# Attention of layer 1: value sums and heads ahead of the next tile's projections, output product behind the rotated rows

## The chip, the cores and the metric

One core of one Trainium2 chip. The time is device microseconds of one execution; the median of several executions is compared. The engines are TensorE (PE; its weight loads are PEld), VectorE (DVE), ScalarE (ACT), GpSimd (POOL) and SyncE (SP), which issues most transfers.

## The reference

A perceiver of two layers over x (32 sequences of 32 rows, width 512) and a context of 257 rows for each sequence. Each layer adds to x a cross attention, a causal self attention and a mixture of eight experts, each on a layer norm of x. The change lies in layer 1, between its two first parts:

```python
def _L1_xattn_ref(qm, km, vm):
    qkm = jnp.einsum('bqd,bkd->bqk', qm, km) * scale
    out = jnp.einsum('bqk,bkd->bqd', qkm, vm)
    return jax.nn.softmax(out, axis=-1)

def _L1_attn_ref(x, Wq, Wk, Wv, Wo):          # HS = 128, two query heads, one key and value head
    k = apply_rope(x @ Wk.T)
    v = x @ Wv.T
    q = apply_rope(jnp.einsum('btd,hkd->bhtk', x, Wq))
    scores = jnp.einsum('bhtk,bsk->bhts', q, k) * scale
    w = jax.nn.softmax(jnp.where(causal, scores, -jnp.inf), axis=-1)
    out = jnp.einsum('bhts,bsk->bhtk', w, v)
    return out.transpose(0, 2, 1, 3).reshape(B, T, NKV * HS) @ Wo.T

x = x + _L1_xattn_ref(_layernorm(x, axis=-1), ctx_1024, ctx_1024)
x = x + _L1_attn_ref(_layernorm(x, axis=-1), L1_attn_Wq, L1_attn_Wk, L1_attn_Wv, L1_attn_Wo)
x = x + _L1_ffn_ref(_layernorm(x, axis=-1), L1_ffn_router_w, L1_ffn_w1, L1_ffn_w2)
```

## The kernel before

`build` (L2247) runs five phases one after the other: cross attention and self attention of layer 0, the experts of layer 0, `phase_layer1` (L1707), and the experts of layer 1. Only `phase_layer1` is touched. It works on 8 tiles of 128 rows (four sequences each). The way of one tile t through it:

- norm0 (DVE: statistics, then a power on POOL for the reciprocal root, then the scaled row `xn[0]`), four transposes on PE (XT0), a copy `xT0` on ACT;
- LS: scores against the context (PE), copied by ACT (`scores`), the last column split by DVE (`last_score`) and transposed (LT, with a third small transpose of `lsl`), LO: the linear output (PE);
- `feature_max` (DVE), `feature_exp` (ACT), `feature_softmax` (DVE: adds it to x and takes the statistics of the second norm), `normed(1)` (DVE, `xn[1]`);
- XT1: four transposes (PE), `xh` (ACT, the high part), `low_x` (DVE, the low part), QKV: twelve 128x512 products (PE);
- `rotate` (DVE, L1896, which also copied the values v out of the bank at L1908), RT: three transposes (PE), `rT` (ACT), SC: the heads' scores (PE), `softmax` (DVE, L1910: mask and maximum), `exps` (ACT);
- PTT: two transposes (PE), `pT` (ACT), PV: the value sums (PE, `sums`), `heads` (DVE, L1918: makes `o`), OT: two transposes (PE, `heads_T`), `oh` (ACT), `low_o` (DVE), WO: the output product, six 128x512 products (PE, `out`), `add_output` (DVE, L1926);
- variance 2 and `normed(2)` (DVE with POOL), ROWST: four transposes (PE), `rowsT` (ACT), LG: eight products for the routing logits (PE), a copy of them (DVE).

The four engines run one program each, in a loop over PERIODS (L1767), j = -1 to 7. In period j they hold four tiles at different stages: the first norm of tile j+2, the cross attention of tile j, the projections and scores of tile j-1, the value sums to the output product of tile j-2, and the third norm of tile j-3. The routing transposes and logits of the first three tiles are in periods 3 to 5 (EARLY), those of the rest behind the loop. Here "period j" is the stretch between one start of `softmax`'s first instruction (L1912) and the next one, the first of them that of period j-1's end. What remains behind period 7 is written out by hand for each engine ("the tail", TAIL at L1764).

The order inside a period is written by hand, once per engine: DVE's at L1935 to L1962, ACT's at L2031 to L2056, PE's at L2194 to L2222. An engine works strictly in its own order, and waits there by counts of semaphores. PSUM is eight banks in one tensor `R` (all of them are called `l_R` in rows). BANK (L1758) gives each use its bank, ORDER (L1760) the order in which PE uses them in a period, and from both the counts are made that `open_bank`, `wait_made` and `wait_read` wait for. So a bank's next product waits until the earlier content has been read. PE's order in a period before is that of ORDER. SP loads the context of tile t+3 when LS and LO of tile t are made (L1806).

In the rows, PE's transposes of all kinds carry L2086 and are told apart by their input: `l_xn` (XT0, XT1), `l_sm` (PTT), `l_r` (RT), `l_o` (OT), `rows` (ROWST). L2100 and L2103 are the split products (QKV with `l_wqkv`, WO with `l_wo`), L2121 LS, L2138 and L2143 LO, L2161 SC, L2173 PV, L2092 LG. ACT's L2000 and L2004 are its copies.

Of the kernel before, what the change touches and what calls it, by code (L numbers as in the profile page):

```python
# [27 lines left out]
P = 128  # L28
# [1678 lines left out]
def phase_layer1(nc, core, inputs):  # L1707
# [6 lines left out]
    with ExitStack() as ctx:  # L1714
# [43 lines left out]
        BANK = {"LS": 0, "XT1": 1, "PTT": 2, "LT": 3, "XT0": 4, "QKV": 6, "PV": 2, "LO": 7, "OT": 1,  # L1758
                "RT": 3, "SC": 4, "WO": 6}
        ORDER = (("LS", 0), ("XT1", 1), ("PTT", 2), ("XT0", -1), ("LT", 0), ("QKV", 1), ("ROWST", 3), ("PV", 2), ("LO", 0),  # L1760
                 ("OT", 2), ("RT", 1), ("LG", 3), ("WO", 2), ("SC", 1))

        EARLY = 3
        TAIL = (("XT1", 7), ("PTT", 6), ("ROWST", 3), ("QKV", 7), ("PV", 6), ("LG", 3), ("RT", 7), ("OT", 6), ("ROWST", 4),  # L1764
                ("SC", 7), ("WO", 6), ("LG", 4), ("PTT", 7), ("ROWST", 5), ("PV", 7), ("LG", 5), ("OT", 7), ("WO", 7),
                ("ROWST", 6), ("LG", 6), ("ROWST", 7), ("LG", 7))
# [78 lines left out]
        def _(dve):  # L1845
# [50 lines left out]
            def rotate(t):  # L1896
# [11 lines left out]
                dve.tensor_copy(v[t % 2][:], bank("QKV", t)[:, W3:W3 + HS]).then_inc(free[place["QKV", t][0]], 1)  # L1908
# [26 lines left out]
            for j in PERIODS:  # L1935
# [4 lines left out]
                if is_tile(j - 1):  # L1940
                    low_x(j - 1)
                if is_tile(j - 3):
                    variance(2, j - 3)
                    normed(2, j - 3, core.rows[:, j - 3, :])
                if is_tile(j + 2):
                    norm0(j + 2)
                if is_tile(j - 1):
                    rotate(j - 1)
                if is_tile(j - 2):
                    heads(j - 2)  # L1950
                if is_tile(j):
                    feature_max(j)
                if is_tile(j - 2):
                    low_o(j - 2)
# [9 lines left out]
            low_x(7)  # L1964
            variance(2, 5)
            normed(2, 5, core.rows[:, 5, :])
            rotate(7)
            heads(6)
            logits(3)
            low_o(6)  # L1970
            softmax(7)
            add_output(6)
            variance(2, 6)
            normed(2, 6, core.rows[:, 6, :])
            logits(4)
            heads(7)
            logits(5)
            low_o(7)
            add_output(7)
            variance(2, 7)  # L1980
            normed(2, 7, core.rows[:, 7, :])
            logits(6)
# [14 lines left out]
        def _(act):  # L1997
# [32 lines left out]

            for j in PERIODS:  # L2031
                if is_tile(j):
                    scores(j)
                if is_tile(j - 1):
# [3 lines left out]
                if is_tile(j + 1):  # L2038
                    copy("XT0", j + 1, flat(xT0[:]), D)
# [10 lines left out]
                if is_tile(j - 2):  # L2050
                    high("OT", j - 2, flat(oh[:]), 2 * P, oh_ready)
                if is_tile(j):
                    feature_exp(j)
                if is_tile(j - 1):
                    copy("RT", j - 1, flat(rT[:]), W3)
# [3 lines left out]
            rows_T(3)  # L2059
# [261 lines left out]
```

## Time and profile before

| what | us |
|---|---|
| median of 3 runs | 1858.52 (1856.36 to 1867.75) |
| the profiled execution, its own time | 1858.11 |
| its span in the trace | 1856.3 |
| PE busy in the span | 1724.9 (93%) |
| DVE busy in the span | 969.1 (52%) |
| ACT busy in the span | 642.1 (35%) |

The span is what the trace covers, and what lies around it is 1.8 us. Times in rows are from the span's start. The phase of the change begins near 1108 us and ends near 1263 us. A row of a timeline gives start, duration, engine, line, operation, output from input, shape and count; in square brackets how long the engine had been idle before it, and who released it. In a window's row, the number after POOL's is the clock that TensorE was granted, as a share of 2.4 GHz.

### The profile page before, as it was taken

How to read it: one execution, taken by the hardware profiler on the slowest of the kernel's cores; microseconds unless marked ns; L12 is line 12 of the kernel's file. 1: busy time of each engine (PE TensorE's matmuls, PEld its weight loads, DVE VectorE, ACT ScalarE, POOL GpSimd, SP SyncE). 2: the span in 40 equal slices, each digit the busy share in tenths (PEclk: the TensorE clock that was granted, in tenths of full speed). 3: DMA queues.
4: the chain of work that ended last, by engine and by line, in shares of the span. 5: the costliest groups of instructions: out<-in, count | busy, mean ns of one | idle time of the engine just before them, and what ended most of it. 6: DMA issues, size and time to landing. Idle time of an engine off the chain costs nothing. (4 is left out here: it accounts for less than half of the span.)

```text
span 1856.3 us, 39153 instructions
## 1 busy us (share of the span) xinstructions
PE 1724.9 (93%) x15100; PEld 1359.1 (73%) x15101; DVE 969.1 (52%) x1588; ACT 642.1 (35%) x1343; POOL 519.0 (28%) x401
## 2 busy tenths in 40 slices
PE   6999999999987999779999986885999999999998
PEld 5777777777755788558888764564888888888886
DVE  2444444344445777457547515777263874748801
ACT  2333333333333111134555433332333333333332
POOL 1111111111102110025655532101443443333432
PEclk9999999999997999779999998996999999999999
DMA  7301111111003000056556729606343663645513
GB/s 255 98 24 46 45 45 34 45 34 34 23 1 129 9 15 15 21 199 181 160 150 190 250 76 399 247 24 210 97 136 105 198 194 100 193 125 187 175 23 102
DMA packets 115867, 213.24 MB, mean 115 GB/s; under 512 B 9128, under 2 KB 30248, under 8 KB 115776
## 3 DMA queue, kind: packets, MB, share of 16 engines
q1 hardware_dynamic: 105760, 188.34, 29.7%
q0 software_dynamic: 10016, 23.60, 6.2%
q8 instruction: 68, 1.11, 0.2%
q14 instruction: 23, 0.19, 0.0%
HBM read 189.03 MB, written 22.87 MB: 114 GB/s over the span
## 5 line engine op out<-in xcount | busy, mean ns | idle before, releaser
L1514 POOL TENSOR_TENSOR x_hl<-rows,x_hh 128x512 fp32r<-128x512 f32 x138 | 192.2, 1393 | 262.8 <-ACT x_hh L1556 261.8
L1653 PE MATMUL x_YP<-x_w2l,x_hh 128*128 128x512 f32 x552 | 228.7, 414 | 1.4 <-DVE x_w2l L1444 0.6
L1623 PE MATMUL x_HP<-x_w1l,x_xh 128*128 128x512 f32 x552 | 222.9, 404 | 1.6 <-ACT x_xh L1531 0.8
L1624 PE MATMUL x_HP<-x_w1h,x_xh 128*128 128x512 f32 x552 | 218.3, 395 | 0.0
L1654 PE MATMUL x_YP<-x_w2h,x_hh 128*128 128x512 f32 x552 | 216.8, 393 | 0.0
L1442 DVE CAST x_w1h<-x_stage 128x1024 fp32r<-128x1024 f32 x88 | 99.7, 1133 | 223.8 <-PE x_HP L1628 221.6
L1541 ACT ACTIVATE rows<-x_HP 128x512 f32<-128x512 f32 x138 | 82.7, 600 | 373.3 <-PE x_HP L1628 372.5
L298 POOL TENSOR_TENSOR c_ctxl<-c_raw,c_ctxh 128x1024 fp32r<-128x1024 f32 x30 | 71.2, 2375 | 387.1 <-ACT c_ctxh L454 387.1
L1628 PE MATMUL x_HP<-x_w1h,x_xl 128*128 128x512 f32 x552 | 149.5, 393 | 0.0
L1657 PE MATMUL x_YP<-x_w2h,x_hl 128*128 128x512 f32 x552 | 148.5, 391 | 0.0
L476 ACT ACTIVATE c_sm<-c_sm,c_nmax 128x257 f32<-128x257 f32 x128 | 64.1, 503 | 208.9 <-DVE c_nmax L405 208.9
L1444 DVE TENSOR_TENSOR x_w1l<-x_stage,x_w1h 128x1024 fp32r<-128x1024 f32 x96 | 127.7, 1336 | 6.6
L1442 DVE CAST x_w2h<-x_stage 128x1024 fp32r<-128x1024 f32 x96 | 111.0, 1156 | 36.7 <-PE x_YP L1657 36.4
L1444 DVE TENSOR_TENSOR x_w2l<-x_stage,x_w2h 128x1024 fp32r<-128x1024 f32 x96 | 125.1, 1303 | 7.5 <-issue 0.4
L1499 POOL TENSOR_TENSOR x_xl<-rows,x_xh 128x512 fp32r<-128x512 f32 x46 | 69.8, 1518 | 196.6 <-ACT x_xh L1531 187.1
L1623 PEld LDWEIGHTS x_HP<-x_w1l,x_xh 128*128 128x128 f32 x552 | 105.5, 191 | 23.2 <-DVE x_w1l L1444 2.4
L1628 PEld LDWEIGHTS x_HP<-x_w1h,x_xl 128*128 128x128 f32 x552 | 104.8, 190 | 22.7
L1624 PEld LDWEIGHTS x_HP<-x_w1h,x_xh 128*128 128x128 f32 x552 | 105.7, 191 | 21.0
L1657 PEld LDWEIGHTS x_YP<-x_w2h,x_hl 128*128 128x128 f32 x552 | 103.6, 188 | 23.4
L103 PE MATMUL c_KV<-c_ctxl,c_wkh 128*128 128x512 f32 x256 | 107.8, 421 | 13.1 <-DVE c_ctxl L362 13.1
L1653 PEld LDWEIGHTS x_YP<-x_w2l,x_hh 128*128 128x128 f32 x552 | 104.0, 188 | 20.1 <-issue 1.2
L1654 PEld LDWEIGHTS x_YP<-x_w2h,x_hh 128*128 128x128 f32 x552 | 104.1, 189 | 18.4
(393 smaller groups left out, 3298.2 us busy)
## 6 DMA issues: line engine op xcount, KB each, us to landing
x_stage<-in_w SPq DMA_DIRECT2D x192, 512.0 KB, 4.0
l_ctxT<-in_ctxT SPq DMA_DIRECT2D x32, 516.0 KB, 11.2
c_raw<-in_ctxT SPq DMA_DIRECT2D x32, 512.0 KB, 3.8
l_ctxn<-in_ctx SPq DMA_DIRECT2D x32, 512.0 KB, 7.5
c_maskt<-in_mask SPq DMA_DIRECT2D x8, 514.0 KB, 4.4
rows_out<-rows SPq DMA_DIRECT2D x16, 256.0 KB, 2.0
sums<-x SPq DMA_DIRECT2D x2, 2048.0 KB, 12.5
x<-sums SPq DMA_DIRECT2D x16, 256.0 KB, 4.5
```

What stands on the lines that cost most here:

```text
L103: pe.matmul(out, x_high, w_low, start=first, stop=False)
L298: pool.tensor_tensor(ctxl[:, slot, :, e, :], raw[:, r], ctxh[:, slot, :, e, :].bitcast(F32), ALU.subtract).then_inc(ctx_split, 1)
L1442: dve.tensor_copy(high, stage[:, q % RING])
L1444: dve.tensor_tensor(low, stage[:, q % RING], high.bitcast(F32), ALU.subtract).then_inc(split, 1)
L1514: pool.tensor_tensor(hl[:, 4 * c:4 * c + 4, :].rearrange("p k n -> p (k n)"), g[c % 2], hh[:, 4 * c:4 * c + 4, :].rearrange("p k n -> p (k ...
L1541: act.activation(h[c % 2], HP[:, c % 2, :], ACT.Copy).then_inc(h_copied, 1)
L1623: pe.matmul(HP[:, c % 2, :], xh[:, k, :], w1l[:, k, cols], start=(k == 0), stop=False)
L1624: pe.matmul(HP[:, c % 2, :], xh[:, k, :], w1h[:, k, cols], start=False, stop=False)
L1628: op = pe.matmul(HP[:, c % 2, :], xl[:, k, :], w1h[:, k, cols], start=False, stop=(k == K - 1))
L1653: pe.matmul(YP[:, 0, :], hh[:, k, :], w2l[:, k, :], start=(k == 0), stop=False)
L1654: pe.matmul(YP[:, 0, :], hh[:, k, :], w2h[:, k, :], start=False, stop=False)
L1657: op = pe.matmul(YP[:, 0, :], hl[:, k, :], w2h[:, k, :], start=False, stop=(k == NF - 1))
```

## The change

On all three engines the order of a period is written anew, and BANK, ORDER and TAIL with it. On PE, XT0 of tile j+1 comes right behind LS of tile j; PV of tile j-2 comes ahead of QKV of tile j-1, OT of tile j-2 ahead of LO of tile j, and WO of tile j-2 behind RT of tile j-1 and ahead of the routing logits. DVE does `heads` right behind `low_x`, `low_o` and `feature_max` right behind `rotate`, and norm0 of tile j+2 behind them. ACT copies `xT0` first, `rT` ahead of the exponential, and it now also copies v out of the QKV bank (`values`), with a wait for the rotation; DVE no longer does. XT0 moves from the bank of SC to that of LO. Behind the loop the orders are changed in the same sense.

```diff
--- before.py
+++ after.py
@@ -1755,15 +1755,15 @@
         w_high, w_low, xh_ready, oh_ready, last_split = (sem(a) for a in ("w_high", "w_low", "xh_ready", "oh_ready", "last_split"))
 
 
-        BANK = {"LS": 0, "XT1": 1, "PTT": 2, "LT": 3, "XT0": 4, "QKV": 6, "PV": 2, "LO": 7, "OT": 1,
-                "RT": 3, "SC": 4, "WO": 6}
-        ORDER = (("LS", 0), ("XT1", 1), ("PTT", 2), ("XT0", -1), ("LT", 0), ("QKV", 1), ("ROWST", 3), ("PV", 2), ("LO", 0),
-                 ("OT", 2), ("RT", 1), ("LG", 3), ("WO", 2), ("SC", 1))
+        BANK = {"LS": 0, "XT0": 7, "XT1": 1, "PTT": 2, "LT": 3, "PV": 2, "QKV": 6, "OT": 1, "LO": 7,
+                "RT": 3, "WO": 6, "SC": 4}
+        ORDER = (("LS", 0), ("XT0", -1), ("XT1", 1), ("PTT", 2), ("LT", 0), ("PV", 2), ("QKV", 1), ("ROWST", 3), ("OT", 2),
+                 ("LO", 0), ("RT", 1), ("WO", 2), ("LG", 3), ("SC", 1))
 
         EARLY = 3
-        TAIL = (("XT1", 7), ("PTT", 6), ("ROWST", 3), ("QKV", 7), ("PV", 6), ("LG", 3), ("RT", 7), ("OT", 6), ("ROWST", 4),
-                ("SC", 7), ("WO", 6), ("LG", 4), ("PTT", 7), ("ROWST", 5), ("PV", 7), ("LG", 5), ("OT", 7), ("WO", 7),
-                ("ROWST", 6), ("LG", 6), ("ROWST", 7), ("LG", 7))
+        TAIL = (("XT1", 7), ("PTT", 6), ("ROWST", 3), ("PV", 6), ("QKV", 7), ("OT", 6), ("LG", 3), ("RT", 7), ("WO", 6),
+                ("ROWST", 4), ("SC", 7), ("LG", 4), ("ROWST", 5), ("PTT", 7), ("LG", 5), ("PV", 7), ("ROWST", 6), ("OT", 7),
+                ("LG", 6), ("WO", 7), ("ROWST", 7), ("LG", 7))
         PERIODS = range(-1, T)
         place, counts = {}, [0] * 8
         uses = [(name, j - lag) for j in PERIODS for name, lag in ORDER
@@ -1905,7 +1905,6 @@
                                       wide("sin")[:, :, :, c].to_broadcast([P, 3, HS // 2]), ALU.mult)
                 dve.drain()
                 dve.tensor_tensor(r[:], t1[:], t2[:], ALU.add).then_inc(r_made, 1)
-                dve.tensor_copy(v[t % 2][:], bank("QKV", t)[:, W3:W3 + HS]).then_inc(free[place["QKV", t][0]], 1)
 
             def softmax(t):
                 wait_made(dve, "SC", t)
@@ -1939,19 +1938,19 @@
                     last_score(j)
                 if is_tile(j - 1):
                     low_x(j - 1)
+                if is_tile(j - 2):
+                    heads(j - 2)
                 if is_tile(j - 3):
                     variance(2, j - 3)
                     normed(2, j - 3, core.rows[:, j - 3, :])
+                if is_tile(j - 1):
+                    rotate(j - 1)
+                if is_tile(j - 2):
+                    low_o(j - 2)
+                if is_tile(j):
+                    feature_max(j)
                 if is_tile(j + 2):
                     norm0(j + 2)
-                if is_tile(j - 1):
-                    rotate(j - 1)
-                if is_tile(j - 2):
-                    heads(j - 2)
-                if is_tile(j):
-                    feature_max(j)
-                if is_tile(j - 2):
-                    low_o(j - 2)
                 if is_tile(j):
                     feature_softmax(j)
                 if 0 <= j - 3 < EARLY:
@@ -1962,24 +1961,24 @@
                     normed(1, j, xn[1][:])
             add_output(5)
             low_x(7)
+            heads(6)
             variance(2, 5)
             normed(2, 5, core.rows[:, 5, :])
             rotate(7)
-            heads(6)
+            low_o(6)
             logits(3)
-            low_o(6)
             softmax(7)
             add_output(6)
+            logits(4)
             variance(2, 6)
             normed(2, 6, core.rows[:, 6, :])
-            logits(4)
+            logits(5)
             heads(7)
-            logits(5)
             low_o(7)
+            logits(6)
             add_output(7)
             variance(2, 7)
             normed(2, 7, core.rows[:, 7, :])
-            logits(6)
             logits(7)
             wide8 = lambda a: a[:].unsqueeze(2).to_broadcast([P, T, E])
             dve.drain()
@@ -2028,15 +2027,19 @@
             def rows_T(t):
                 copy("ROWST", t, flat(rowsT[:]), D)
 
+            def values(t):
+                act.wait_ge(r_made, t + 1)
+                act.activation(v[t % 2][:], bank("QKV", t)[:, W3:W3 + HS], ACT.Copy).then_inc(free[place["QKV", t][0]], 1)
+
             for j in PERIODS:
                 if is_tile(j):
                     scores(j)
+                if is_tile(j + 1):
+                    copy("XT0", j + 1, flat(xT0[:]), D)
                 if is_tile(j - 1):
                     high("XT1", j - 1, flat(xh[:]), D, xh_ready)
                 if is_tile(j - 2):
                     copy("PTT", j - 2, flat(pT[:]), 2 * P)
-                if is_tile(j + 1):
-                    copy("XT0", j + 1, flat(xT0[:]), D)
                 if is_tile(j):
                     scores_T(j)
                 if j == -1:
@@ -2049,22 +2052,26 @@
                     rows_T(j - 3)
                 if is_tile(j - 2):
                     high("OT", j - 2, flat(oh[:]), 2 * P, oh_ready)
+                if is_tile(j - 1):
+                    values(j - 1)
+                if is_tile(j - 1):
+                    copy("RT", j - 1, flat(rT[:]), W3)
                 if is_tile(j):
                     feature_exp(j)
                 if is_tile(j - 1):
-                    copy("RT", j - 1, flat(rT[:]), W3)
                     exps(j - 1)
             high("XT1", 7, flat(xh[:]), D, xh_ready)
             copy("PTT", 6, flat(pT[:]), 2 * P)
             rows_T(3)
+            high("OT", 6, flat(oh[:]), 2 * P, oh_ready)
+            values(7)
             copy("RT", 7, flat(rT[:]), W3)
-            high("OT", 6, flat(oh[:]), 2 * P, oh_ready)
             rows_T(4)
             exps(7)
+            rows_T(5)
             copy("PTT", 7, flat(pT[:]), 2 * P)
-            rows_T(5)
+            rows_T(6)
             high("OT", 7, flat(oh[:]), 2 * P, oh_ready)
-            rows_T(6)
             rows_T(7)
             act.wait_ge(lshift, 1)
             act.activation(lg[:], lg[:], ACT.Exp).then_inc(lexp, 1)
@@ -2194,52 +2201,52 @@
             for j in PERIODS:
                 if is_tile(j):
                     scores(j)
+                if is_tile(j + 1):
+                    x_T(0, j + 1)
                 if is_tile(j - 1):
                     x_T(1, j - 1)
                 if is_tile(j - 2):
                     exps_T(j - 2)
-                if is_tile(j + 1):
-                    x_T(0, j + 1)
                 if is_tile(j):
                     scores_T(j)
+                if is_tile(j - 2):
+                    sums(j - 2)
                 if is_tile(j - 1):
                     qkv(j - 1)
                 if 0 <= j - 3 < EARLY:
                     rows_T(j - 3)
                 if is_tile(j - 2):
-                    sums(j - 2)
+                    heads_T(j - 2)
                 if is_tile(j):
                     linear(j)
+                if is_tile(j - 1):
+                    rotated_T(j - 1)
                 if is_tile(j - 2):
-                    heads_T(j - 2)
-                if is_tile(j - 1):
-                    rotated_T(j - 1)
+                    out(j - 2)
                 if 0 <= j - 3 < EARLY:
                     logits(j - 3)
-                if is_tile(j - 2):
-                    out(j - 2)
                 if is_tile(j - 1):
                     head_scores(j - 1)
             x_T(1, 7)
             exps_T(6)
             rows_T(3)
+            sums(6)
             qkv(7)
-            sums(6)
+            heads_T(6)
             logits(3)
             rotated_T(7)
-            heads_T(6)
+            out(6)
             rows_T(4)
             head_scores(7)
-            out(6)
             logits(4)
+            rows_T(5)
             exps_T(7)
-            rows_T(5)
+            logits(5)
             sums(7)
-            logits(5)
+            rows_T(6)
             heads_T(7)
+            logits(6)
             out(7)
-            rows_T(6)
-            logits(6)
             rows_T(7)
             logits(7)
```

## Rows read from the trace of the kernel before

**Rows 1.** Windows, all engines: periods 2, 3 to 5, 6, 7, rest; after PEclk: DMA share, GB/s

```profile
1147.97:1160.64 12.67, 11.87 (x97) 7.74 (x93) 9.49 (x29) 4.61 (x14) 1.10 (x2) 1.00 1.04 401
1160.64:1208.89 48.25, 42.06 (x315) 28.78 (x307) 34.79 (x100) 15.62 (x45) 4.93 (x9) 0.93 0.64 234
1208.89:1221.61 12.72, 12.27 (x109) 8.02 (x101) 10.09 (x30) 4.61 (x14) 1.10 (x2) 1.00 0.06 22
1221.61:1234.29 12.68, 10.96 (x81) 6.75 (x70) 10.08 (x30) 4.12 (x13) 1.10 (x2) 1.00 0.05 21
1234.29:1262.67 28.38, 21.36 (x111) 17.51 (x111) 14.72 (x43) 7.41 (x20) 2.19 (x4) 0.76 0.08 29
```

**Rows 2.** Waits, 1110 to 1264 us: us in total, times, longest

```profile
PE l_R L2086 <- DVE l_o L1923: 6.1, 5, 1.8
...
DVE l_sm L1912 <- PE l_R L2161: 2.0, 2, 1.2
```

**Rows 3.** Timeline of PE, period 5: start us, us, engine, line

```profile
1205.07 0.44 PE L2086 MATMUL l_R<-table,l_o 128*128 128x128 f32 x2 [1.77 <-DVE l_o L1923]
```

**Rows 4.** Timeline of PE, period 6

```profile
1212.26 0.47 PE L2100 MATMUL l_R<-l_wqkvl,l_xh 128*128 128x512 f32 x1
...
1215.10 0.61 PE L2173 MATMUL l_R<-l_v,l_pT 128*128 128x128 f32 x4
1215.46 0.47 PE L2138 MATMUL l_R<-l_ctxl,l_lastT 96*128 96x512 f32 x1
1215.87 1.92 PE L2143 MATMUL l_R<-l_ctxn,l_lT 128*32 128x512 f32 x16
1217.85 0.44 PE L2086 MATMUL l_R<-table,l_o 128*128 128x128 f32 x2
1218.12 0.49 PE L2086 MATMUL l_R<-table,l_r 128*128 128x128 f32 x3
```

**Rows 5.** Timeline of DVE, period 6

```profile
1208.89 0.42 DVE L1912 SCALAR_TENSOR_TENSOR l_sm<-l_R,table 128x256 f32<-128x256 f32 x1
...
1212.80 0.69 DVE L1848 BATCH_NORM_STATS2 l_stats<-x 128x6 f32<-128x512 f32 x1
...
1214.64 0.55 DVE L1856 TENSOR_SCALAR rows<-x,l_mv,l_rstd 128x512 f32<-128x512 f32 x1 [0.67 <-POOL l_rstd L1823]
...
1217.86 0.69 DVE L1887 TENSOR_REDUCE l_fm<-l_R 128x1 f32<-128x512 f32 x1
...
1219.44 0.16 DVE L1891 RECIPROCAL l_fi<-l_fs 128x1 f32<-128x1 f32 x1 [0.28 <-ACTq L2018]
```

**Rows 6.** Timeline of ACT, period 6

```profile
1211.12 0.59 ACT L2004 ACTIVATE l_xh<-l_R 128x512 fp32r<-128x512 f32 x1
1211.60 0.39 ACT L2000 ACTIVATE l_pT<-l_R 128x256 f32<-128x256 f32 x1
...
1218.61 0.68 ACT L2017 ACTIVATE l_ex<-l_R,l_fm 128x512 f32<-128x512 f32 x1
...
1219.49 0.49 ACT L2000 ACTIVATE l_rT<-l_R 128x384 f32<-128x384 f32 x1
```

**Rows 7.** Timeline of DVE, period 2

```profile
1151.86 0.70 DVE L1848 BATCH_NORM_STATS2 l_stats<-x 128x6 f32<-128x512 f32 x1
...
1154.33 0.56 DVE L1901 TENSOR_TENSOR l_t<-l_R,table 128x384 f32<-128x384 f32 x1
```

**Rows 8.** Timeline of DVE, the first norm behind the weight splits

```profile
1130.87 0.55 DVE L1856 TENSOR_SCALAR l_xn<-x,l_mv,l_rstd 128x512 f32<-128x512 f32 x1 [9.03 <-POOL l_rstd L1823]
```

**Rows 9.** Timeline of PE, the last output product and the last logits

```profile
1250.46 0.80 PE L2100 MATMUL l_R<-l_wol,l_oh 128*128 128x512 f32 x1 [0.47 <-ACT l_oh L2004]
...
1258.89 1.85 PE L2092 MATMUL l_R<-l_rw,l_rowsT 128*128 128x8 f32 x8 [0.78 <-ACT l_rowsT L2000]
```

**Rows 10.** Windows of 1 us, granted clock behind the idle of periods 3 and 5

```profile
1174.00:1175.00 1.00, 1.00 (x3) 0.81 (x4) 0.85 (x3) 0.42 (x1) 0.00 (x0) 0.50 1.00 381
1206.00:1207.00 1.00, 1.00 (x8) 0.95 (x8) 0.64 (x3) 0.89 (x3) 0.00 (x0) 1.00 0.00 0
```

More of the change, by code:

```diff
@@ L1944, in _ @@
                     normed(2, j - 3, core.rows[:, j - 3, :])
-                if is_tile(j + 2):
-                    norm0(j + 2)
                 if is_tile(j - 1):
@@ L1949, in _ @@
                 if is_tile(j - 2):
-                    heads(j - 2)
+                    low_o(j - 2)
                 if is_tile(j):
                     feature_max(j)
-                if is_tile(j - 2):
-                    low_o(j - 2)
+                if is_tile(j + 2):
+                    norm0(j + 2)
                 if is_tile(j):
```

## The prediction

> **What bounds the kernel now.** I read the page first, for the whole: a span of 1856.3 us, TensorE (PE) busy for 93% of it, and a chain of waits that ends last made almost only of the two expert phases. The change touches neither. So I asked for the stretch of the phase that it does touch, layer 1's attention (about 1108 to 1263 us of the span), by windows cut at one fixed place, the start of VectorE's (DVE) masking of the scores (L1912), one window per period of the loop. [rows 1] shows four things. Period 2 takes 12.67 us. Periods 3, 4 and 5 (those that hold a next tile's first norm, a finished tile's norm and the routing transposes at once) take 48.25 us together. Periods 6 and 7 take 12.72 and 12.68, and everything behind them 28.38. PE is busy 11.87 of 12.67, 42.06 of 48.25 and 12.27 of 12.72 us: high, but its granted clock is 1.00 in some windows and 0.93 or 0.76 in others.
>
> Then the waits. [rows 2] names two that the change is about: PE's transposes of the heads wait for `l_o` five times, 6.1 us in all, and the masking waits for PE twice, 2.0 us. The timeline of period 5 shows one of the first kind, 1.77 us [rows 3]; those of periods 3 and 4 are its like, the other two are short. That wait exists because DVE makes `o` behind norm0, rotation and the copy of v.
>
> The question is whether PE or the loop through DVE and ScalarE (ACT) closes a period. Period 7 has four transposes fewer on PE than period 6 and PE busy for 10.96 us instead of 12.27, yet it is no shorter [rows 1]; and the masking has no wait for PE in front of it [rows 5]. So DVE and ACT with their turns on PE close a period, and PE has more than 1 us to spare. I therefore follow that loop through the new order, and not PE's sum.
>
> **Periods 6 and 7, the plain case.** All offsets are from the masking at 1208.89. Before: QKV starts at 3.37, the linear output LO ends at 1215.87 + 1.92, offset 8.90, `feature_max` starts at 8.97, `feature_exp` at 9.72, the reciprocal at 10.55, the next masking at 12.72 [rows 1, 4, 5, 6]. From reciprocal to next masking it is 2.17.
> After: ACT's copy of xT0 now stands ahead of xh and pT. It takes one slot of a 128x512 copy, 0.48 (1211.12 to 1211.60) [rows 6], so xh ends near 3.30 and pT runs 3.19 to 3.58. The value sums (PV) now stand ahead of QKV and need pT: they start at 3.61 and take 0.36 (1215.10 to 1215.46). QKV starts at 3.97, 0.60 late. It takes 2.84 (1212.26 to 1215.10), the two head transposes 0.27 (1217.85 to 1218.12), LO 2.33 (1215.46 to 1217.79) [rows 4]: LO ends at 9.41, 0.51 late. `feature_max` takes 0.69 [rows 5] and is no longer what the exponential waits for. In ACT's queue the copy of the rotated rows now stands ahead of it. The transposes (0.49) run 9.45 to 9.94 [rows 4], their copy (0.49) follows [rows 6] and the exponential starts at about 10.42, 0.7 late. Its 0.83 to the reciprocal (1218.61 to 1219.44) [rows 5, 6] and the 2.17 give 13.42: period 6 costs 0.70 more. Period 7 has no x transposes of a next tile, so no xT0 copy is in the way and pT is on time: 0.24 less, +0.5.
>
> **Period 2.** It has norm0 of tile 4 but no finished tile. Before, that norm lies between `low_x` and the rotation, stats at 1151.86 and rotation at 1154.33, 2.47 us [rows 7], all of it beside PE's QKV. After, it stands behind `feature_max` and ahead of `feature_softmax`, with no PE work to wait for: nothing hides it. The 0.69 and a 0.08 gap of `feature_max`, then 2.47, put the reciprocal at 9.45 + 3.24 = 12.69 and the masking at 14.86, against 12.67: +2.2. DVE idles instead between `low_x` (done near 4.0) and the end of QKV near 7.0. This is the cover that the change takes away.
>
> **Periods 3 to 5.** Here the finished tile's norm stays ahead of the rotation. `o` is made at once behind PV: PV's result at 3.61 + 0.61 = 4.22, `o` done at 4.66 (0.42 for 128x256, as the masking [rows 5]); stats from 4.74, rows 1.84 later at 6.58 (1212.80 to 1214.64), done at 7.13 [rows 5]. PE finished QKV at 6.81 and waits 0.35 for them; their four transposes take about 0.5 (an estimate from 0.27 for two), then 0.27 and LO's 2.33 end at 10.3. The 1.77 wait on `o` is gone, and DVE now idles about 1.1 us for LO, since rotation and `low_o` end near 9.2. `feature_max`, norm0 and `feature_softmax` as in period 2, with 0.07 for the logits copy: next masking at 10.33 + 3.24 + 2.24 = 15.8. Three times that is 47.4 against 48.25 [rows 1]: -0.85. The 1.77 us of PE, three times, come back almost wholly as DVE's exposed norm.
>
> **Start.** Norm0 of tile 2 waits 9.03 us for GpSimd (busy splitting weights), and `feature_max` of tile 0 stands behind it [rows 8]. Moved ahead, `feature_max`, its exponential and most of what follows it lie inside that wait: -1.5 (0.69, and the 0.8 of the exponential). Period 1 then has its QKV earlier, but pays norm0 of tile 3 uncovered, an estimated +1.2. Together -0.3; bounds -2.5 and +1.
>
> **The copy of v** leaves DVE (some 0.2 us of its queue) and goes to ACT behind the wait for the rotation. Behind it in ACT's queue is only the rotated rows' copy, which waits for PE until LO is through; nothing is lost. Bounds -0.2 and +0.3 a period (a 128x256 copy takes 0.39 there [rows 6]). The new bank places (xT0 with LO, xT0 no longer with the scores) add waits on copies done over 1 us before. SyncE's loads hang on LS and LO of tiles three ahead, which land many us early; no row of PE shows a wait for them.
>
> **Tail.** Tile 7's rotation is some 0.65 late as above, tile 6's output product now stands ahead of tile 7's scores, and the masking of tile 7 comes at about 11.2 instead of 9.7 behind the last window's start. Of that only about 1 us reaches `o` of tile 7, since before it waited for the finished tile's norm in DVE's queue. Then the logits of tile 6 stand ahead of the last output product: 1.85 us for eight such matmuls at the lower clock, as the last group has it; the product itself starts at 1250.46 now, offset 16.17 [rows 9]. I get about 18.4 for its start, +2.2; with the upper clock +0.3. The 12.21 us from its start to the window's end (1262.67) stay [rows 1, 9].
>
> **Sum:** -0.3 + 2.2 - 0.85 + 0.7 + 0.5 + 2.2 = +4.4.
>
> **Clock.** After the idle of that kind in period 3 the granted clock read 0.50 at 1174, 1.2 instead of 2.4 GHz; behind the same idle of period 5, at 1206, it read 1.00 [rows 3, 10]. The 2.0 us that masking waited for PE [rows 2] are its price before, in two of seven periods, and my sum for periods 3 to 5 has none. In the new order PE has idle stretches of 1.1 to 2.0 us behind xT0's transposes, waiting for `xn1`, in every period. Each half-speed stretch costs at most what two did, 2.0 us, and at least nothing; I take two at 1.2: +2.4.
> The Trainium skill (TensorE: Matmul & The Clock Gate, "A second HAM failure mode: psum-queue depth-cycling") says that small idles between groups of matmuls can make the clock swing between its two levels and that the loss is in the re-warming. The trace agrees that such idles sometimes, not always, bring 0.50. The sum without this rule would be the +4.4 above.
>
> The profiled execution took 1858.11 us for its span of 1856.3, 0.4 below the median of the runs, 1858.52. 1858.1 + 4.4 + 2.4 = 1864.9, and I say **1865**.
>
> **Rivals.**
> (a) PE closes the periods, and its waits go without return. For it: PE is the busiest engine in every window. Against it: the masking follows DVE's queue. It would give three waits of 1.77 (-5.3), the 2.0 of masking, and 1.5 at the start: 1858.1 - 8.8 = 1849.
> (b) The lower clock takes hold. One mechanism: PE stands still behind xT0's transposes until DVE has made `xn1`, and QKV and LO behind that run at 1.2 GHz. It decides once this happens in most periods. Each stretch costs up to 2.0; seven of them in place of my 2.4 give +11.6: 1874, and 1880 if the start and tail join. For it: the idle in each period; against: period 5 kept its clock behind its 1.77 us [rows 10].
> (c) Nothing to be seen: my moved norm is hidden by something that I overlook and the tail is at the upper clock; +4.4 shrinks by 2.2 and 1.9: 1858 to 1859.
>
> **How the numbers follow.** Forecast 0.55, own range 1861 to 1870; (a) 0.14; (b) 0.17; (c) 0.14. The range of 8 in 10 takes (c) and most of (b), and leaves out most of (a): 1855 to 1875. One per cent is 18.6 us, about what a measurement of this kernel can tell from no change. The whole phase is some 155 us, so faster by that needs a ninth of it: 0.01. Slower by that is only the far end of (b): 0.05. Within 1%: 0.94.
>
> **What would show it.** Windows cut at the masking: period 2 near 14.9, 3 to 5 near 15.8 each, 6 and 7 near 13.4 and 13.2, the rest near 30.6. No wait of PE on `l_o` over 0.5; new waits of DVE for PE at `feature_max` (about 1 us in periods 3 to 5) and at the rotation in period 2 (2 to 3 us); PE waiting on `l_xn` in each period. Norm0's stats right behind `feature_max`. I am wrong if period 2 stays near 12.7 (a cover that I missed), or if 3 to 5 fall below 14.5 (PE was the bound), or if the granted clock is below 0.85 in most windows.

## The result and the profile after

The median of 7 runs is 1875.34 us (1871.0 to 1878.87) against 1860.51 us of 7 runs of the kernel before: a ratio of 1.007, 95% interval 1.0056 to 1.0083. The forecast was 1865, 6.5 over the 1858.52 then known, with a range to 1875. The measured median lies 0.3 us above that range's end; 2.0 us of its distance from the forecast are that the kernel before read 1860.51 over more runs, and the ratio put on 1858.52 gives 1871.5. So the change costs about twice what I had forecast, some 13 us by the ratio (14.8 between the medians) for 6.5, and still less than one per cent.

The profiled execution has a span of 1870.7 us, 14.4 more than [rows 1]'s. Not all of that is the change. The phase's first statistics start at 1115.03 us here and at 1111.26 us in the trace of before, behind the same code; over the twelve kernels profiled in this case that start lay between 1111.3 and 1116.8 us. So 3.8 us of the 14.4 come from ahead of the phase and 10.8 from within it; what follows the phase took 0.2 less. These are the windows of the changed kernel, cut at the masking as those of [rows 1] (L1912 is L1911 now): periods 2, 3, 4, 5, 6, 7, and the rest.

```profile
1151.09:1167.77 16.68, 14.66 (x93) 9.97 (x93) 9.18 (x27) 4.88 (x15) 1.09 (x2) 0.80 1.03 395
1167.77:1183.68 15.91, 13.49 (x105) 9.00 (x105) 11.44 (x33) 5.37 (x16) 1.64 (x3) 1.00 0.74 276
1183.68:1199.53 15.85, 13.76 (x108) 8.96 (x106) 11.44 (x35) 5.38 (x16) 1.64 (x3) 1.00 0.73 270
1199.53:1216.70 17.17, 15.31 (x108) 10.33 (x105) 11.52 (x34) 5.38 (x16) 1.83 (x4) 0.90 0.26 85
1216.70:1231.57 14.87, 12.82 (x89) 8.51 (x89) 9.89 (x27) 4.88 (x15) 0.90 (x2) 0.89 0.05 19
1231.57:1244.59 13.02, 9.81 (x65) 6.30 (x57) 9.70 (x29) 4.40 (x14) 1.10 (x2) 1.00 0.05 20
1244.59:1277.23 32.64, 23.00 (x111) 18.75 (x111) 14.48 (x42) 7.47 (x21) 2.19 (x4) 0.70 0.07 25
```

The first stretch, from the first statistics to the first masking, went from 36.71 to 36.06 us. Side by side, in us (forecast: the row of before and my steps, without the clock's term; "filled" is an experiment below):

| stretch | before | forecast | after | filled |
|---|---|---|---|---|
| first | 36.71 | 36.4 | 36.06 | 35.30 |
| period 2 | 12.67 | 14.86 | 16.68 | 14.80 |
| periods 3 to 5 | 48.25 | 47.4 | 48.93 | 47.88 |
| period 6 | 12.72 | 13.42 | 14.87 | 13.36 |
| period 7 | 12.68 | 13.2 | 13.02 | 12.99 |
| rest | 28.38 | 30.6 | 32.64 | 32.78 |
| all | 151.41 | 155.9 | 162.20 | 157.11 |

The 48.25 of the kernel before are themselves not at one clock. Its periods 3, 4 and 5, one by one:

```profile
1160.64:1177.40 16.76, 14.10 (x101) 9.77 (x93) 11.62 (x34) 5.21 (x15) 2.19 (x4) 0.90 0.99 369
1177.40:1193.41 16.01, 14.25 (x109) 9.81 (x112) 11.64 (x34) 5.21 (x15) 1.65 (x3) 0.92 0.69 241
1193.41:1208.89 15.48, 13.71 (x113) 9.20 (x117) 11.54 (x33) 5.20 (x15) 1.09 (x2) 0.98 0.23 82
```

Below, a "half-speed stretch" is some microseconds in a row at a granted clock near 0.50. Periods 3 and 4 hold one each; period 5, at 15.48 and 0.98, is taken as the undisturbed one.

The waits of the changed kernel show who stands still now. The wait of PE for `l_o` of [rows 2] is no longer among its thirty longest.

```profile
PE l_R L2093 <- DVE l_xn L1856: 26.9, 10, 6.2
...
DVE l_t L1901 <- PE l_R L2110: 9.4, 5, 3.6
...
DVE l_fm L1887 <- PE l_R L2150: 7.3, 8, 3.4
```

PE waits for `xn1` (and at the start `xn0`) for 26.9 us in ten places (19.5 us in six before), and DVE waits for PE at the rotation for 9.4 us in five places and at `feature_max` for 7.3 in eight, where it had waited for less than one in all. Period 2 on DVE:

```profile
1160.12 0.56 DVE L1901 TENSOR_TENSOR l_t<-l_R,table 128x384 f32<-128x384 f32 x1 [3.64 <-PE l_R L2110]
...
1162.46 0.69 DVE L1887 TENSOR_REDUCE l_fm<-l_R 128x1 f32<-128x512 f32 x1 [0.29 <-PE l_R L2150]
1163.24 0.69 DVE L1848 BATCH_NORM_STATS2 l_stats<-x 128x6 f32<-128x512 f32 x1
...
1165.16 0.55 DVE L1856 TENSOR_SCALAR l_xn<-x,l_mv,l_rstd 128x512 f32<-128x512 f32 x1 [0.73 <-POOL l_rstd L1823]
1165.62 0.16 DVE L1891 RECIPROCAL l_fi<-l_fs 128x1 f32<-128x1 f32 x1
...
1167.77 0.41 DVE L1911 SCALAR_TENSOR_TENSOR l_sm<-l_R,table 128x256 f32<-128x256 f32 x1
```

The rotation waits 3.64 us for the projections (2.26 in the filled kernel, whose projections are at full speed), in the place where norm0 lay before [rows 7]. The norm's statistics start at 1163.24, right behind `feature_max`, and the reciprocal of `feature_softmax` waits behind them until 1165.62, 3.16 us behind the start of `feature_max`, though ScalarE had ended the exponential that it needs at 1164.06. On PE the same period reads:

```profile
1152.52 1.11 PE L2093 MATMUL l_R<-table,l_xn 128*128 128x128 f32 x4 [2.57 <-DVE l_xn L1856]
...
1155.61 0.77 PE L2107 MATMUL l_R<-l_wqkvl,l_xh 128*128 128x512 f32 x1
...
1159.00 1.08 PE L2110 MATMUL l_R<-l_wqkvh,l_xl 128*128 128x512 f32 x4
```

PE stood still for 2.57 us behind the transposes of XT0. Then eight products took 3.39 us from 1155.61 to 1159.00, where eight such take about 1.9 at the upper clock. The window's granted clock is 0.80, and 1.00 in periods 3, 4 and 7.

### The profile page after: what moved, and what is told of

Its sections match the earlier page's. It is cut to its first block and busy times, and to the rows that moved or that the text cites. A ratio compares the mean times of both kernels' runs of the same rounds, so it can differ in the third digit from the quotient of the medians.

```text
span 1870.7 us, 39152 instructions
## 1 busy us (share of the span) xinstructions
PE 1732.0 (93%) x15100; PEld 1364.4 (73%) x15101; DVE 967.0 (52%) x1580; ACT 643.5 (34%) x1351; POOL 517.7 (28%) x401
## 5 line engine op out<-in xcount | busy, mean ns | idle before, releaser
L1442 DVE CAST x_w2h<-x_stage 128x1024 fp32r<-128x1024 f32 x96 | 110.4, 1150 | 36.9 <-PE x_YP L1657 36.4
L103 PE MATMUL c_KV<-c_ctxl,c_wkh 128*128 128x512 f32 x256 | 108.3, 423 | 13.1 <-DVE c_ctxl L362 13.1
```

Of the source, the lines that this page charges most:

```text
L103: pe.matmul(out, x_high, w_low, start=first, stop=False)
L1442: dve.tensor_copy(high, stage[:, q % RING])
```

## The experiments

The labels e1 to e11 name the kernels of this section. Each is compared with the kernel before on the same chip. Ratios have 95% intervals; windows are from the masking as above, out of one profile each.

**The norm's place.** In the changed kernel, norm0 back ahead of the rotation (e1):

```diff
+                if is_tile(j + 2):
+                    norm0(j + 2)
                 if is_tile(j - 1):
                     rotate(j - 1)
...
-                if is_tile(j + 2):
-                    norm0(j + 2)
```

> The changed kernel, with norm0 of the tile after next put back ahead of the rotation on VectorE; all else as changed. Theory (the moved norm lost its cover): the window of period 2 falls from 16.7 us to about 13.4 at full clock (up to 15.2 with a half-speed stretch), periods 3 to 5 from 15.9 at full clock to about 15.4, the first stretch gives up the 1.5 us of the early feature_max and wins 2.2 in period 1. In all about 3.5 us less than the changed kernel, so still some 7 to 8 above the kernel before. Rival (the order of value sums and heads is what costs, the norm's place is free): period 2 keeps its 14.9 at full clock and the sum is unchanged.

1868.22 us, ratio 1.0022 (1.001 to 1.0033). Period 2 read 14.91 at a granted clock of 0.89, periods 3 to 5 15.71, 15.64 and 15.94, period 6 13.32 at 1.00, and period 7 14.57 at 0.88 (13.02 in the changed kernel). Period 2 alone doesn't decide: with a half-speed stretch of 1.0 to 1.9 us in it (the prices found below) it would be 13.0 to 13.9 at full clock, an estimate, near the theory's 13.4. Periods 3 and 4 fell by 0.2 rather than 0.5. The first stretch rose from 36.06 to 37.92, where I had it fall by 0.7: a miss. In all the phase of this profile is 1.5 us shorter than the changed kernel's, for 3.5 expected, and that profile is of the slowest of the twelve runs. The sign is the theory's, the size is not shown here.

And the other way round, in the kernel before, norm0 alone moved (e5):

```diff
-                if is_tile(j + 2):
-                    norm0(j + 2)
                 if is_tile(j - 1):
                     rotate(j - 1)
...
                     low_o(j - 2)
+                if is_tile(j + 2):
+                    norm0(j + 2)
                 if is_tile(j):
                     feature_softmax(j)
```

> The kernel before, with one edit of the change alone: norm0 of the tile after next behind low_o and ahead of feature_softmax on VectorE. Theory (the norm's cover lies ahead of the rotation): period 2 rises from 12.67 us to about 14.9, periods 3 to 5 by 0.5 each over 15.5 at full clock, periods 6 and 7 stay at 12.7; the first stretch gains up to 1.5 from the early feature_max and loses 1 to 2 in period 1. In all 3 to 4 us over the kernel before. Rival (the cover is not what costs; value sums ahead of the projections do): period 2 stays within 0.5 us of 12.67.

1864.8 us, ratio 1.0018 (1.0005 to 1.003). Its windows of periods 2, 4 and 6:

```profile
1149.70:1164.56 14.86, 13.06 (x105) 7.94 (x97) 9.39 (x29) 4.61 (x14) 1.10 (x2) 0.97 1.04 398
...
1180.40:1195.86 15.46, 13.15 (x105) 8.96 (x105) 11.64 (x36) 5.32 (x15) 1.64 (x3) 1.00 0.78 267
...
1212.33:1225.03 12.70, 10.81 (x77) 7.36 (x81) 10.08 (x31) 4.61 (x14) 1.10 (x2) 1.00 0.06 23
```

Period 2 rises from 12.67 to 14.86, by 2.19 us, while the value sums and heads stay where they were: the rival is out. Period 6, which has no norm0, stays. Period 4 is not 0.5 us dearer but even with period 5 of before (15.48), and period 3, at full clock too, has 15.84; period 5 had a half-speed stretch (16.47 at 0.90). Where a finished tile's norm stays ahead of the rotation, moving the other one costs little.

**The clock.** In the changed kernel, work that nobody needs was put into PE's idle stretch behind XT0 (e6, the "filled" kernel of the table):

```diff
                 if is_tile(j + 1):
                     x_T(0, j + 1)
                 if is_tile(j - 1):
+                    for _ in range(12):
+                        pe.transpose(R[:, 3, 384:512], tab("ident"), tab("ident"))
                     x_T(1, j - 1)
```

> The changed kernel, with twelve added transposes of the identity (into a bank that nobody holds at that time, read by nobody) on TensorE between XT0 and XT1 of each period, in its idle stretch; they add 1.3 us of work in a wait of 1.1 to 2.0 us. Theory (idle in that place brings the half-speed stretches): the granted clock stays near 1.00 in periods 2 to 7, so that periods 2, 5 and 6 read 14.9, 15.9 and 13.5 us instead of 16.7, 17.2 and 14.9; about 4.5 us less in all, plus 1.4 at the tail if its stretch in the projections of tile 7 goes too. Rival (the clock falls for another reason): as many windows at 0.50 as in the changed kernel and no gain, or up to 0.3 us more per period where the wait is shorter than the added work.

1868.22 us, ratio 1.0037 (1.0024 to 1.0051). Its windows of periods 2 to 7:

```profile
1149.42:1164.22 14.80, 12.93 (x102) 8.53 (x101) 9.18 (x27) 4.89 (x15) 1.10 (x2) 1.00 1.04 402
1164.22:1180.13 15.91, 14.21 (x112) 9.42 (x111) 11.43 (x33) 5.38 (x16) 1.64 (x3) 1.00 0.93 337
1180.13:1195.97 15.84, 14.94 (x120) 10.27 (x118) 11.44 (x35) 5.38 (x16) 1.64 (x3) 1.00 0.74 266
1195.97:1212.10 16.13, 15.24 (x122) 10.54 (x120) 11.51 (x34) 5.37 (x16) 1.84 (x4) 1.00 0.29 95
1212.10:1225.46 13.36, 12.58 (x101) 8.29 (x99) 9.80 (x28) 4.89 (x15) 0.90 (x2) 1.00 0.06 21
1225.46:1238.45 12.99, 10.97 (x77) 7.62 (x69) 9.70 (x29) 4.41 (x14) 1.09 (x2) 1.00 0.05 20
```

The clock is 1.00 in all six, and periods 2, 5 and 6 read 14.80, 16.13 and 13.36 for 16.68, 17.17 and 14.87. Every other difference in these six is under 0.1 us. So adding work takes 4.5 us off the six periods, and with 0.8 in the first stretch and 0.1 lost behind them the whole phase is 5.1 us shorter: the price of a half-speed stretch is 1.9, 1.0 and 1.5 us here. The stretch at the tail's projections, which the fill doesn't reach, stayed. These sizes are from one profile each; the ratio is below the changed kernel's 1.0056 to 1.0083, but not clear of the four kernels e2, e3, e7 and e9 that differ from it in a detail (1.0041 to 1.0054). What speaks for the cause beside the sizes: in each of these four, as in the changed kernel, at least three of the six periods have a half-speed stretch, and in the filled one none has. The Trainium skill (TensorE: Matmul & The Clock Gate, "A second HAM failure mode: psum-queue depth-cycling") lays such a loss to small idles between groups of matmuls. This run agrees: with the idle filled the clock stayed up.

**What costs nothing.** The copy of v back on DVE, all else as changed (e2):

```diff
                 dve.tensor_tensor(r[:], t1[:], t2[:], ALU.add).then_inc(r_made, 1)
+                dve.tensor_copy(v[t % 2][:], bank("QKV", t)[:, W3:W3 + HS]).then_inc(free[place["QKV", t][0]], 1)
...
-                if is_tile(j - 1):
-                    values(j - 1)
...
-            values(7)
```

> The changed kernel, with the copy of v back on VectorE behind the rotation. Theory (that copy is hidden on ScalarE and nearly so on VectorE): every window of a period is within 0.1 us of the changed kernel's at the same clock, 15.85 for period 4, since VectorE has an idle of about 1 us at feature_max to take the 0.2 in. Rival (ScalarE's new wait for the rotation delays the rotated rows and the exponential): windows fall by 0.3 us or more each, 2 us in all.

1872.31 us, ratio 1.0044 (1.0029 to 1.0058). Period 4 read 15.83 for 15.85, the others 16.69, 15.85, 16.92, 14.92 and 13.00. All but period 5 (16.92 for 17.17, a half-speed stretch in both) are within 0.1 of the changed kernel's: nothing to be seen.

The exponential ahead of the rotated rows' copy on ACT (e3, two statements exchanged):

> The changed kernel, with the exponential of the features ahead of the rotated rows' copy on ScalarE, as before the change. Theory (in periods 6 and 7 the exponential waits for that copy, elsewhere norm0 hides it): periods 6 and 7 fall by about 0.5 us each (13.0 to 12.5 for period 7), periods 2 to 5 are unchanged at the same clock. Rival (the exponential is bound by feature_max either way): nothing changes.

1871.21 us, ratio 1.0041 (1.0029 to 1.0052). Period 7 read 12.90 for 13.02, not 12.5: my 0.5 was mis-sized, as the exponential waits for the end of `feature_max` anyway, and the copy adds 0.1. Here the half-speed stretches fell into periods 3, 4, 5 and 6 (16.78, 16.91, 17.20, 14.82) and hardly into period 2 (14.78). Which period is hit is not a matter of its own work.

**The tail.** PE in the changed kernel, behind the last masking: the last heads, tile 6's logits (1.85 us at half clock), and then the last output product.

```profile
1262.70 0.64 PE L2093 MATMUL l_R<-table,l_o 128*128 128x128 f32 x2
1263.68 1.85 PE L2099 MATMUL l_R<-l_rw,l_rowsT 128*128 128x8 f32 x8 [0.35 <-ACT l_rowsT L1999]
1265.39 0.77 PE L2107 MATMUL l_R<-l_wol,l_oh 128*128 128x512 f32 x1
```

In the first of two experiments the product was put ahead of those logits on PE (e7):

```diff
-            logits(6)
             out(7)
+            logits(6)
```

> The changed kernel, with the last tile's output product ahead of the logits of tile 6 on TensorE behind the loop, as before the change. Theory (those logits, 1.7 us at half clock, stand on the path to the last output product and nothing else takes their place): from the last masking to the end it is 1.7 us less than the changed kernel's 19.8, near 18.1. Rival (the end is bound by the rows' transposes and copies, which must be done in any order): within 0.4 us of 19.8.

1871.85 us, ratio 1.0054 (1.0036 to 1.0072), and 19.94 us from the last masking to the end: the rival's number, though for another reason. DVE's own order shows it:

```profile
1264.00 0.42 DVE L1870 TENSOR_TENSOR l_ol<-l_R,l_oh 128x256 fp32r<-128x256 f32 x1 [1.27 <-ACT l_oh L2003]
1268.49 0.17 DVE L1931 COPY l_lg<-l_R 128x8 f32<-128x8 f32 x1 [4.07 <-PE l_R L2099]
1268.58 0.68 DVE L1927 TENSOR_TENSOR x<-x,l_R 128x512 f32<-128x512 f32 x1
```

The product ended at 1266.95, 1.4 us earlier than in the changed kernel if both are taken from the last masking, but the addition (L1927) stands behind the copy of tile 6's logits (L1931) in DVE's queue, and that copy waited 4.07 us for the logits, which now came later on PE. So the same exchange was made on both engines (e9; on PE as in e7, on DVE as here):

```diff
             low_o(7)
-            logits(6)
             add_output(7)
             variance(2, 7)
             normed(2, 7, core.rows[:, 7, :])
+            logits(6)
```

> The changed kernel, with the last output product ahead of tile 6's logits on TensorE, and now also the last add_output and its norm ahead of the copy of those logits on VectorE (in e7 that copy stood in VectorE's queue between the product and the addition). Theory (the logits of tile 6 are on the path through both queues): the output product ends near 9.4 us behind the last masking and the addition starts there, 1.3 us earlier than in the changed kernel; the end comes 1.3 to 1.5 us earlier, 18.4 instead of 19.8. Rival: still within 0.3 us of 19.8.

```profile
1261.14 0.42 DVE L1870 TENSOR_TENSOR l_ol<-l_R,l_oh 128x256 fp32r<-128x256 f32 x1 [1.26 <-ACT l_oh L2003]
1264.12 0.69 DVE L1927 TENSOR_TENSOR x<-x,l_R 128x512 f32<-128x512 f32 x1 [2.56 <-PE l_R L2110]
```

The addition now waits for the product alone (2.56 us, at 1264.12, 9.38 us behind the last masking at 1254.74), and the end comes at 18.27 for 19.80. From that addition to the end it is 8.89 us, and 8.90 in the changed kernel, so all of it lies ahead of the addition: the eight logits products of tile 6 ahead of the last chain were worth 1.5 us, at half clock in both. The ratio, 1.0044 (1.0028 to 1.006), doesn't tell it from the changed kernel's kin; the window does, in one profile.

The other part of the tail is that its last masking comes late. The stretch up to it, in the kernel before, in the changed one, and in e11 below, which has the tail of before:

```profile
1234.29:1244.03 9.74, 7.50 (x48) 6.39 (x49) 6.90 (x19) 3.56 (x10) 1.10 (x2) 1.00 0.08 29
...
1244.59:1257.43 12.84, 10.26 (x53) 8.50 (x53) 6.71 (x18) 3.84 (x11) 1.09 (x2) 0.87 0.06 22
...
1239.90:1250.97 11.07, 8.84 (x48) 7.85 (x49) 6.99 (x19) 3.67 (x10) 1.10 (x2) 0.85 0.07 25
```

Three kernels have the tail of before with tile 7's first projections at half speed: they read 11.07 (e5 and e11) and 11.32 (e10). So a half-speed stretch there costs 1.3 to 1.6 us, and the new order of the tail the other 1.5 to 1.8.

**The change's core alone (e11).** In the kernel before, only the value sums and the head transposes moved ahead on PE, `heads` and `low_o` on DVE:

```diff
+                if is_tile(j - 2):
+                    sums(j - 2)
                 if is_tile(j - 1):
                     qkv(j - 1)
...
-                if is_tile(j - 2):
-                    sums(j - 2)
+                if is_tile(j - 2):
+                    heads_T(j - 2)
                 if is_tile(j):
                     linear(j)
-                if is_tile(j - 2):
-                    heads_T(j - 2)
```

> The kernel before, with the part of the change that its name speaks of alone: value sums ahead of the projections and head transposes ahead of the linear output on TensorE, heads and low_o ahead on VectorE; norm0, the exponential, xT0, v, the output product and the tail stay as before. Theory (the heads' move itself is nearly free and takes the 1.77 us wait away; the norm's move and the clock cost): periods 3 to 5 near 14.9 us at full clock against 15.5, periods 2, 6 and 7 near 12.95 against 12.7, so 1 us less to 1 us more than the kernel before, plus 1.3 us for each half-speed stretch that it adds. Rival (the heads' move makes the projections late and that is the loss): periods 2, 6 and 7 at 13.3 or more, and periods 3 to 5 above 15.5.

1862.8 us, ratio 0.9995 (0.9983 to 1.0006): no difference. Its windows of periods 2 and 4:

```profile
1153.82:1167.67 13.85, 13.40 (x109) 8.31 (x105) 9.20 (x29) 4.71 (x14) 1.10 (x2) 0.92 1.03 396
...
1183.14:1198.62 15.48, 13.27 (x113) 8.87 (x109) 11.45 (x36) 5.21 (x15) 1.65 (x3) 1.00 0.77 269
```

Periods 6 and 7 read 12.89 and 12.92, as expected. Period 2 has a half-speed stretch that the kernel before hasn't, and costs 1.2 more (12.67); the expectation had 12.95 and 1.3 for such a stretch. Periods 3 to 5 read 15.47, 15.48 and 15.47, 0.5 over my 14.9, which missed this on DVE:

```profile
1194.49 0.42 DVE L1870 TENSOR_TENSOR l_ol<-l_R,l_oh 128x256 fp32r<-128x256 f32 x1
1194.82 0.68 DVE L1887 TENSOR_REDUCE l_fm<-l_R 128x1 f32<-128x512 f32 x1
1196.38 0.16 DVE L1891 RECIPROCAL l_fi<-l_fs 128x1 f32<-128x1 f32 x1 [0.88 <-ACTq L2018]
```

With `low_o` ahead of `feature_max`, nothing is left to do during the exponential, and DVE waits 0.88 us for it, where it had waited 0.28 [rows 5]. That eats the gain of the earlier heads. PE stood still for 1.77 us in front of the head transposes of these periods before, and for nothing there now (a part is back as its wait for the rotated rows, 4.2 us in all for 0.6), yet at full clock the period is as long as the undisturbed one (15.48).

**A version that beats both, by a third of a per cent.** If DVE's queue closes periods 3 to 5, two norms' worth of waits for GpSimd in it can be halved. In the kernel before (e10):

```diff
                 if is_tile(j - 3):
                     variance(2, j - 3)
+                if is_tile(j + 2):
+                    variance(0, j + 2)
+                if is_tile(j - 3):
                     normed(2, j - 3, core.rows[:, j - 3, :])
                 if is_tile(j + 2):
-                    norm0(j + 2)
+                    wait_made(dve, "XT0", j + 1)
+                    normed(0, j + 2, xn[0][:])
```

> The kernel before, with one of the three edits of e8 alone: the statistics of the two norms of a period together, both scaled rows behind them. Theory (most of the gain of e8 in periods 3 to 5 is the saved wait for GpSimd and what it covers): periods 3 to 5 at 14.3 to 14.6 us where the clock holds, period 2 unchanged at 12.7 (it has one norm only), first stretch unchanged at 36.7. In all 3 to 5 us below the kernel before. Rival (the copy of v on ScalarE made most of it): periods 3 to 5 stay above 15.0.

1857.54 us, ratio 0.9966 (0.9952 to 0.998). DVE in period 3, and the windows of periods 3 to 5:

```profile
1170.21 0.15 DVE L1852 TENSOR_SCALAR l_veps<-l_mv 128x1 f32<-128x1 f32 x1
1170.46 0.70 DVE L1848 BATCH_NORM_STATS2 l_stats<-x 128x6 f32<-128x512 f32 x1
...
1171.56 0.54 DVE L1856 TENSOR_SCALAR rows<-x,l_mv,l_rstd 128x512 f32<-128x512 f32 x1
1172.61 0.55 DVE L1856 TENSOR_SCALAR l_xn<-x,l_mv,l_rstd 128x512 f32<-128x512 f32 x1 [0.51 <-POOL l_rstd L1823]
1173.07 0.55 DVE L1901 TENSOR_TENSOR l_t<-l_R,table 128x384 f32<-128x384 f32 x1
```

```profile
1164.93:1179.43 14.50, 12.81 (x105) 8.69 (x99) 11.44 (x34) 5.21 (x15) 1.88 (x3) 1.00 0.96 345
1179.43:1193.58 14.15, 13.12 (x113) 8.97 (x105) 11.45 (x35) 5.21 (x15) 1.88 (x3) 1.00 0.85 297
1193.58:1207.72 14.14, 13.13 (x113) 8.97 (x105) 11.45 (x35) 5.21 (x15) 1.88 (x3) 1.00 0.41 148
```

The finished tile's row (1171.56) has no wait for GpSimd in front of it and norm0's has 0.51, where each had a full wait of its own, 0.67 in the first's case [rows 5]. The three periods take 42.8 us for 48.25; as two of those three had a half-speed stretch before, three times the undisturbed 15.48 is the fairer measure, and 3.6 us the gain. PE, busy for 13.1 of 14.15 us, kept its clock in them, but not in the tail: there 1.6 us were lost to a half-speed stretch (11.32 for 9.74), so that the whole phase is 3.7 us shorter than before.

With `feature_max` of tile 0 ahead of the norm of tile 2 and v copied by ACT besides (e8):

> A version to beat both. The kernel before, with three edits: the statistics of the two norms of a period stand one behind the other on VectorE and both scaled rows behind them, so that only one wait for GpSimd's power remains; feature_max of tile 0 stands ahead of the norm that waits for the weight splits; the copy of v is ScalarE's. Theory (VectorE's queue closes periods 3 to 5): these fall by about 1.3 us each, to 14.2 at full clock; periods 2, 6 and 7 by 0.2 at most; the first stretch by 1.3 to 36.7 - 1.3. In all 5 us below the kernel before. Rival (TensorE closes them): periods 3 to 5 stay at 15.5 and over, and only the first stretch gains.

1854.07 us, ratio 0.9963 (0.9949 to 0.9978). The first stretch is 36.08 and periods 3 to 5 are 14.32, 13.95 and 14.24. The two further edits bring 0.8 us in the first stretch, of 1.3 expected, and 0.2 a period at most (period 5 has none of it). Period 2 had a half-speed stretch here (13.38 at 0.89), and the tail none (9.55 up to the last masking). Next to the paired norms alone the runs don't tell them apart.

## Why the prediction was right or wrong

- **What closes a period** (DVE and ACT with their turns on PE) was right. In e10 one edit to DVE's queue alone took 3.6 us off periods 3 to 5, at a clock of 1.00 against the 0.98 of the undisturbed period. Rival (a), that PE closes them and its wait for the heads comes back as time, falls: e11 takes that wait away and gains nothing.
- **Period 2, the lost cover,** was right to 0.1 us: 14.86 forecast, 14.80 in the filled kernel and 14.86 with the norm moved alone. Period 6 was right in its sum (13.42; 13.36), but its parts were not: the copy ahead of the exponential costs 0.1 (e3, read in period 7), so the rest is the later projections. Periods 3 to 5 at 47.4 were 47.9 at full clock. Period 7 was forecast at 13.2 and read 13.0.
- **The clock is the term that was mis-sized.** I took two half-speed stretches at 1.2 us beyond my sums, 2.4 in all. In the loop the changed kernel had one in each of periods 2, 5 and 6, at 1.9, 1.0 and 1.5 us by the filled kernel: 4.4 us, where the two of the kernel before, in periods 3 and 4, had already been counted as gone in the -0.85. One more lay in the tail's projections of tile 7, at 1.3 to 1.6. This is some 6 us for the 2.4. It was rival (b)'s mechanism, to which I had given 0.17, at about half of its number of periods; 1.0 to 1.9 each lies below its 2.0 bound. Its own sum was off as well: seven stretches at 2.0 in place of my 2.4 give 1864.9 + 11.6 = 1876.5 and not 1874, since the 2.4 had been taken away twice. My own range, 1861 to 1870, missed both the median and the 1871.5 by the ratio; what the wide range to 1875 took in, it took in for rival (b).
- **The tail** was forecast 2.2 dearer and was 4.3. The order of the logits cost 1.5 (e9, at half clock), as argued. The last masking came 3.1 us later than before (12.84 for 9.74), where I had said 1.5: the order makes 1.5 to 1.8 of it, and the half-speed stretch the rest. I had also let only 1.0 of that delay reach `o` of tile 7, and here the reason failed: `o` starts 4.73 us behind the masking, 4.79 before, so all of it arrives. PE now does the logits of tile 5 ahead of tile 7's value sums, and DVE waits 0.49 us for those. From the last product's start to the end it was 0.4 shorter (11.84 for 12.21).
- **The start** gained 0.65 for a forecast of 0.3, within its bounds. Its two parts were not measured apart.
- **The rest of the measured difference.** The phase accounts for 10.8 us, the medians of the runs say about 13 by ratio, and the four kernels that differ from the changed one in a detail read 1.0041 to 1.0054, 8 to 10 us. What lies between is no larger than the scatter of the phase's start (1111.3 to 1116.8), and its cause stays open.

## What to carry to other kernels

A wait that an engine shows is worth removing only if that engine closes the period; look first at whose queue the next period's first instruction follows, and whether it waits there for another engine. When a step is moved, ask what it was lying beside: this norm cost nothing in front of a product's result and 2.2 us behind it. And where TensorE is not the bound, as here, new short waits on it can still cost time, since its clock may fall behind them (1.0 to 1.9 us a time in this kernel). What did pay was in the queue that closes the period: two norms that share one wait for GpSimd.

## What was not expected of the hardware

PE's clock fell to half in a period in which PE's longest standstill was 1.21 us (period 5, busy for 15.31 of 17.17 us, the half-speed stretch included); in period 3 it stood still for 2.03 us in the same place and kept its clock. In period 5 the four transposes behind the standstill still ran at full speed, in 0.66 us, and the clock read 0.58 only at 1203, after a further wait of 0.38. The first rows of PE behind XT0 in periods 3 and 5 of the changed kernel:

```profile
1169.21 0.66 PE L2093 MATMUL l_R<-table,l_xn 128*128 128x128 f32 x4 [2.03 <-DVE l_xn L1856]
...
1200.96 0.66 PE L2093 MATMUL l_R<-table,l_xn 128*128 128x128 f32 x4 [1.21 <-DVE l_xn L1856]
```

Across kernels with almost the same queue the stretches moved between periods: 2, 5 and 6 in the changed kernel and 3 to 6 in e3. That need not come from e3's edit. In e7, whose loop is the changed kernel's to the letter, period 3 had one too:

```profile
1167.74:1184.15 16.41, 14.60 (x105) 10.23 (x105) 11.43 (x33) 5.37 (x16) 1.64 (x3) 0.90 0.73 269
```

So the number of such stretches differs by one at least between profiles of the same loop. And twelve useless transposes a period made the phase faster, by 5.1 us.
